# Parts of q and k go through a list in DRAM, and ScalarE issues the transfer of the maxima

### What does this kernel compute?

```python
def attention(x, wq, wk, wv, wo):            # x: layer-normed, 64 x 197 x 192, 12 heads of 16
    q, k, v = proj(wq), proj(wk), proj(wv)   # first stage: q and k are rotated after this
    score = jnp.einsum('bhqd,bhkd->bhqk', q, k) / jnp.float32(np.sqrt(dh))
    score = score + jnp.where(causal, jnp.float32(NEG), jnp.float32(0.0))
    attn = jax.nn.softmax(score, axis=-1)
    out = jnp.einsum('bhqk,bhkd->bhqd', attn, v)
    return out.transpose(0, 2, 1, 3).reshape(B, S, D) @ wo.T
```

### What was edited?

The six slots of q and k are put in another order (the same six products). Each part of q or k is now written once to a list `scratch` in DRAM (6 writes for a pair), and each slot is filled by one read of that list (12 reads for a pair); SyncE waits for the write to land before it issues the reads. ScalarE waits for the write of a part, not for the stacking of the whole pair before, before it overwrites that part. ScalarE issues the transfer of the maxima to QT itself, straight after it has copied them. SyncE's program order is rearranged to suit.

```diff
--- before.py
+++ after.py
@@ -115,7 +115,7 @@
     return range(pair_end(i - 1), pair_end(i)) if 0 <= i < PAIRS else range(0)
 
 
-def attention_phase(nc, name, x_dram, h_in, h_out, w, tables, embed, experts=None):
+def attention_phase(nc, name, x_dram, h_in, h_out, scratch, w, tables, embed, experts=None):
 
     with ExitStack() as ctx:
         def sb(n, shape, dt=F32):
@@ -193,6 +193,7 @@
         xt_ps, xs_hi, xs_lo = sem("xt_ps"), sem("xs_hi"), sem("xs_lo")
         qk_ps, rope_done, qk_done = sem("qk_ps"), sem("rope_done"), sem("qk_done")
         hi_done, rest_done, mid_done, lo_done = sem("hi_done"), sem("rest_done"), sem("mid_done"), sem("lo_done")
+        written = [sems(f"written{j}", 3) for j in range(2)]
         stacked = sems("stacked", RING)
         v_ps, v_done = sem("v_ps"), sem("v_done")
         sq_ps, max_done, nm_step, nm_done = sem("sq_ps"), sem("max_done"), sem("nm_step"), sem("nm_done")
@@ -207,9 +208,9 @@
         LN_STEPS = 3
         NM_STEPS = 4
         HI, MID, LO = range(3)
-        Q_SLOTS = (HI, MID, HI, MID, LO, HI)
-        K_SLOTS = (HI, HI, MID, MID, HI, LO)
-        STACK = 2 * 2 * SLOTS * 16
+        Q_SLOTS = (HI, HI, HI, MID, MID, LO)
+        K_SLOTS = (HI, MID, LO, HI, MID, HI)
+        STACK = 2 * SLOTS * 16
         E, PR, M, O, Y = range(5)
         STEPS = PAIRS + Y
         block = ctx.enter_context(nc.Block())
@@ -285,7 +286,7 @@
                     sp.dma_start(h_out[at:at + P], y[g][:, 0]).then_inc(y_out[g], 16)
                     sp.dma_start(h_out[at + P:at + TOK], y[g][0:T1, 1]).then_inc(y_out[g], 16)
 
-            def stack(i, j, part):
+            def write(i, j, part):
                 if i is None:
                     return
                 if part == HI:
@@ -294,17 +295,19 @@
                     sp.wait_ge(mid_done, 2 * i + j + 1)
                 else:
                     sp.wait_ge(lo_done, 2 * i + j + 1)
+                at_least(sp, stacked[i % RING], STACK * (i // RING))
+                sp.dma_start(scratch[i % RING, j, part].rearrange("e d h t -> (d h) e t"), parts[:, 2 * j:2 * j + 2, part])\
+                    .then_inc(written[j][part], 16)
+
+            def stack(i, j, part):
+                if i is None:
+                    return
+                sp.wait_ge(written[j][part], 16 * (i + 1))
                 dst = (QT, KT)[j][i % RING]
                 for slot, wanted in enumerate((Q_SLOTS, K_SLOTS)[j]):
                     if wanted == part:
-                        for e in range(2):
-                            row = slot * DH + e * (DH // 2)
-                            sp.dma_start(dst[row:row + DH // 2], parts[:, 2 * j + e, part]).then_inc(stacked[i % RING], 16)
-
-            def maxima(i, g):
-                if i is not None:
-                    sp.wait_ge(mt_done, image(i, g) + 1)
-                    sp.dma_start(QT[i % RING][SK:SK + MROWS, :, g * TOK:(g + 1) * TOK], mT[:, g]).then_inc(mrows_in[g], 16)
+                        sp.dma_start(dst[slot * DH:(slot + 1) * DH], scratch[i % RING, j, part].rearrange("e d h t -> (e d) h t"))\
+                            .then_inc(stacked[i % RING], 16)
 
             for n in range(TILE_BUFS - 1):
                 load(n)
@@ -316,21 +319,25 @@
                         load(tile_at(s, n) + TILE_BUFS - 1)
                 next_tile(0)
                 residuals(v)
+                keep(tile_at(s, 0))
+                next_tile(1)
+                write(i, 0, HI)
+                write(i, 0, MID)
                 stack(i, 0, HI)
-                maxima(o, 1)
-                keep(tile_at(s, 0))
+                write(i, 1, HI)
+                stack(i, 0, MID)
+                keep(tile_at(s, 1))
+                write(i, 0, LO)
                 stack(i, 1, HI)
-                next_tile(1)
-                stack(i, 0, MID)
+                next_tile(2)
+                write(i, 1, MID)
+                stack(i, 0, LO)
                 store(v, 0)
-                keep(tile_at(s, 1))
                 stack(i, 1, MID)
-                stack(i, 0, LO)
-                next_tile(2)
+                write(i, 1, LO)
                 next_tile(3)
+                keep(tile_at(s, 2))
                 stack(i, 1, LO)
-                maxima(m, 0)
-                keep(tile_at(s, 2))
                 store(v, 1)
                 keep(tile_at(s, 3))
             for g in range(2):
@@ -384,6 +391,7 @@
             def third_part(i, j):
                 if i is not None:
                     pool.wait_ge(mid_done, 2 * i + j + 1)
+                    at_least(pool, written[j][LO], 16 * i)
                     nc.gpsimd.tensor_tensor(parts[:, 2 * j:2 * j + 2, LO], rest[:, 2 * j:2 * j + 2],
                                             parts[:, 2 * j:2 * j + 2, MID], ALU.subtract).then_inc(lo_done, 1)
 
@@ -449,23 +457,23 @@
             def first_part(i, j):
                 if i is None:
                     return
-                if j == 0 and i > 0:
-                    act.wait_ge(stacked[(i - 1) % RING], STACK * ((i - 1) // RING + 1))
                 if rope:
+                    at_least(act, written[j][HI], 16 * i)
                     act.wait_ge(qk_done, 4 * i + 2 * j + 2)
                     nc.scalar.copy(parts[:, 2 * j:2 * j + 2, HI], qk[:, 2 * j:2 * j + 2]).then_inc(hi_done, 1)
 
             def first_part_of(i, c):
                 if i is None or rope:
                     return
-                if c == 0 and i > 0:
-                    act.wait_ge(stacked[(i - 1) % RING], STACK * ((i - 1) // RING + 1))
+                if c % 2 == 0:
+                    at_least(act, written[c // 2][HI], 16 * i)
                 act.wait_ge(qk_ps, 4 * i + c + 1)
                 nc.scalar.copy(parts[:, c, HI], ps_work[0:KC, 0:G]).then_inc(hi_done, 1)
 
             def second_part(i, j):
                 if i is not None:
                     act.wait_ge(rest_done, (2 * i + j + 1) if rope else (4 * i + 2 * j + 2))
+                    at_least(act, written[j][MID], 16 * i)
                     nc.scalar.copy(parts[:, 2 * j:2 * j + 2, MID], rest[:, 2 * j:2 * j + 2]).then_inc(mid_done, 1)
 
             def maxima(i, g):
@@ -476,6 +484,8 @@
                     m_bank = ps_front[0:MROWS * HEADS, 0:P].bitcast(BF16)
                     nc.scalar.copy(mT[:, g, T1:TOK], m_bank[:, 0:P])
                     nc.scalar.copy(mT[:, g, 0:T1], m_bank[:, P:TOK]).then_inc(mt_done, 1)
+                    act.wait_ge(mt_done, n + 1)
+                    nc.scalar.dma_start(QT[i % RING][SK:SK + MROWS, :, g * TOK:(g + 1) * TOK], mT[:, g]).then_inc(mrows_in[g], 16)
 
             def value(i, g):
                 if i is not None:
@@ -1655,6 +1665,7 @@
         return nc.dram_tensor(name, shape, F32, kind="Internal").ap()
 
     h_embed, h_attn0, h_experts, h_attn1 = (dram(n, [IMG * TOK, D]) for n in ("h_embed", "h_attn0", "h_experts", "h_attn1"))
+    scratch = nc.dram_tensor("scratch", [RING, 2, 3, 2, DH // 2, HEADS, G], BF16, kind="Internal").ap()
     rows = EXPERTS * capacity() + SPARE_TILES * TS
     sorted_x, sorted_y = dram("sorted_x", [rows, D]), dram("sorted_y", [n_tiles() * TS, D])
     tables0 = {"ident": t["ident"], "rope": t["rope"]}
@@ -1662,7 +1673,7 @@
     with ExitStack() as ctx:
         passed = [ctx.enter_context(nc.semaphore(f"passed_{e}")) for e in ("sp", "pool", "dve", "pe")]
         with nc.cleanup_on_exit():
-            attention_phase(nc, "a0", t["patches"], h_embed, h_attn0, {"tok": t["w_tok"], "qkv": t["wqkv0"], "o": t["wo0"]},
+            attention_phase(nc, "a0", t["patches"], h_embed, h_attn0, scratch, {"tok": t["w_tok"], "qkv": t["wqkv0"], "o": t["wo0"]},
                             tables0, True)
         index_all = ctx.enter_context(nc.sbuf_tensor("index_all", [P, 4 * -(-TILES // 4)], I32))
         table = ctx.enter_context(nc.sbuf_tensor("table", [1, 2, n_tiles()], I32))
@@ -1673,7 +1684,7 @@
                         {"wg": t["wg"], "bg": t["bg"], "w1": t["w1_0"], "b1": t["b1_0"],
                          "w2": t["w2_0"].rearrange("p e c n -> p e (c n)"), "b2": t["b2_0"]}, resident)
             expert_phase(nc, "e", passed, sorted_x, sorted_y, table, tables1, resident)
-        attention_phase(nc, "a1", h_attn0, h_experts, h_attn1, {"qkv": t["wqkv1"], "o": t["wo1"]}, tables1, False,
+        attention_phase(nc, "a1", h_attn0, h_experts, h_attn1, scratch, {"qkv": t["wqkv1"], "o": t["wo1"]}, tables1, False,
                         (sorted_y, index_all))
         ffn_phase(nc, "f1", passed, h_attn1, out,
                   {"w1": t["w1_1"], "b1": t["b1_1"], "w2": t["w2_1"], "b2": t["b2_1"], "alpha_e": t["alpha_e"], "alpha_r": t["alpha_r"]},
```

### Where does the old version spend its time?

The page is one execution under the profiler, slowest core; times in us unless marked ns, Lnnn a source line. Parts: engine busy times, 40 slices in busy tenths (PEclk is TensorE's granted clock), DMA queues, the critical chain, the costliest instruction groups (busy, mean ns, idle before and its releaser), DMA issues. The chain is left out here.

```text
span 3663.0 us, 73550 instructions
## 1 busy us (share of the span) xinstructions
PE 2995.6 (82%) x27030; PEld 2620.4 (72%) x27030; DVE 1906.8 (52%) x4983; ACT 1329.6 (36%) x2996; POOL 962.1 (26%) x1645
## 2 busy tenths in 40 slices
PE   4688888878887886849999748887888888859999
PEld 3576676766676765749999726666766666659999
DVE  3555565555565654743333246555565665544443
ACT  1333333333333332123333214444444444423333
POOL 3322232322322223740000133333333333100000
PEclk8899999998999996559999859998999999979999
DMA  3555555665555634321121145555555555311111
GB/s 106 93 102 111 102 106 99 105 111 99 98 108 101 109 66 145 112 80 56 58 60 53 53 76 100 102 103 101 101 103 103 107 107 104 69 54 53 45 52 39
DMA packets 378801, 325.18 MB, mean 89 GB/s; under 512 B 51203, under 2 KB 360867, under 8 KB 378499
## 3 DMA queue, kind: packets, MB, share of 16 engines
q1 hardware_dynamic: 369026, 301.78, 40.8%
q0 software_dynamic: 9472, 19.38, 1.9%
HBM read 131.36 MB, written 71.66 MB: 55 GB/s over the span
## 5 line engine op out<-in xcount | busy, mean ns | idle before, releaser
L633 DVE TENSOR_REDUCE a_mx<-a_ps_b 128x2 f32<-128x394 f32 (+1 forms) x1024 | 573.1, 566 | 520.4 <-PE a_ps_b L719 516.7
L445 ACT ACTIVATE a_probs<-a_ps_c 128x394 f32<-128x394 f32 (+1 forms) x1024 | 515.2, 504 | 798.6 <-PE a_ps_c L719 795.4
L714 PE MATMUL a_ps_c<-a_QT,a_KT 99*128 99x197 bf16 (+1 forms) x3072 | 374.0, 232 | 151.3 <-DMA a_QT<-a_mT 150.9
L759 PE MATMUL a_ps_work<-a_xs,a_wqk 128*96 128x394 f32 x1280 | 343.2, 406 | 156.5 <-DVE a_xs L598 95.0
L714 PE MATMUL a_ps_b<-a_KT,a_QT 96*128 96x197 bf16 (+1 forms) x3072 | 370.5, 231 | 24.5 <-DMA a_KT<-a_parts 19.3
L759 PEld LDWEIGHTS a_ps_work<-a_xs,a_wqk 128*96 128x96 f32 x1280 | 222.5, 189 | 226.5 <-DVE a_xs L598 110.5
L714 PEld LDWEIGHTS a_ps_c<-a_QT,a_KT 99*128 99x128 bf16 (+1 forms) x3072 | 209.4, 109 | 242.7 <-DMA a_QT<-a_mT 167.3
L387 POOL TENSOR_TENSOR a_parts<-a_rest,a_parts 96x788 bf16<-96x788 f32 x128 | 205.7, 1607 | 441.1 <-ACT a_parts L469 441.1
L719 PE MATMUL a_ps_b<-a_mask_q,a_ident_b 128*128 128x256 bf16 (+1 forms) x1024 | 311.4, 304 | 0.0
L719 PE MATMUL a_ps_c<-a_mask_k,a_ident_b 128*128 128x256 bf16 (+1 forms) x1024 | 311.0, 304 | 0.0
L714 PEld LDWEIGHTS a_ps_b<-a_KT,a_QT 96*128 96x128 bf16 (+1 forms) x3072 | 250.2, 110 | 65.8 <-DMA a_KT<-a_parts 20.2
(11 more groups left out here) (182 smaller groups left out, 5396.7 us busy)
## 6 DMA issues: line engine op xcount, KB each, us to landing
a_QT<-a_parts SPq DMA_DIRECT2D x768, 73.9 KB
a_KT<-a_parts SPq DMA_DIRECT2D x768, 73.9 KB
a_patches<-in_patches SPq DMA_DIRECT2D x99, 480.0 KB, 8.6
h_attn<-a_y SPq DMA_DIRECT2D x128, 96.0 KB
e_x<-sorted_x SPq DMA_DIRECT2D x37, 288.0 KB, 2.7
sorted_y<-e_y SPq DMA_DIRECT2D x37, 288.0 KB
f_h<-h_attn SPq DMA_DIRECT2D x33, 288.0 KB, 3.0
h_embed<-a_h SPq DMA_DIRECT2D x98, 96.0 KB, 7.1
```

Source lines behind the costliest of these rows:

```text
L445: nc.scalar.activation(dst[:, heads[0]:heads[0] + n], ps_c[k % 2][0:size, 0:n * width].rearrange("p (h q) -> p h q", h=n), ACT.Exp, scale= ...
L633: nc.vector.tensor_reduce(mx[0:size, g, t, heads[0]:heads[0] + n], ps_b[k % 2][0:size, 0:n * width].rearrange("p (h q) -> p h q", h=n), AX ...
L714: mm(bank[0:l1 - l0, n * width:(n + 1) * width], left[0:depth, hd, at + l0:at + l1], right[0:depth, hd, at + r0:at + r1], start=(n == 0), ...
L759: last = mm(ps_work[0:KC, 0:G], wqk[:, ws, c * KC:(c + 1) * KC].bitcast(F32R), xs[:, x, at:at + G].bitcast(F32R), start=(n == 0), stop=(n ...
```

### How long did it take before?

| what | value |
|---|---|
| median of 3 runs | 3672.51 us (3665.11 to 3675.55) |
| the profiled execution | 3664.86 us, span 3663.0 us |
| PE (TensorE matmul) busy | 2995.6 us, 82% |
| DVE (VectorE) busy | 1906.8 us, 52% |
| ACT (ScalarE) busy | 1329.6 us, 36% |
| POOL (GpSimd) busy | 962.1 us, 26% |
| hardware DMA queue q1 | 369026 packets, 301.78 MB, 40.8% of 16 engines' time |

### What was expected?

It took TensorE to set the pace in both attention stages, waiting for the row maxima. 3672 us less 210 gained plus 120 given back made about 3585 us, range 3470 to 3720.

### Did it help?

The edit hardly moved the run time (+0.48%).

The changed kernel takes 3680.76 us (median of 20 runs, 3668.35 to 3692.81), the kernel before 3664.87 us (20 runs, 3637.28 to 3675.55): ratio 1.0048, 95% interval 1.003 to 1.0065. It is slower by half a per cent, where a gain of 2.4% was forecast. The profiled execution took 3681.31 us.

What follows compares the result with a forecast made beforehand.

Steps and rivals of the forecast that it cites:

- the price of the second hop: Attention stages: writing parts to DRAM and reading them back leaves TensorE waiting, 1 to 2 us a step in the second.
- a gain of some 25 us: Second attention stage: TensorE's waits for the row maxima in QT go, some 25 us.
- two hops after the last part of k is ready: First-stage step: k's third part, ready at 809.4 us, is written (7.1 us) and read back (8.6), ending near 824 us.
- the price in both stages: Both attention stages: remaining waits after the second hop, slow matmuls included, give back together about 120 us.
- The gain: Both attention stages: taking the maxima transfer off SyncE's queue removes waits and slow matmuls, in full about 210 us.
- 118 us of waits: First attention stage: TensorE's waits for the maxima go, 32 steps at 3.7 us.
- about 70 us of slow matmuls: Matmuls slowed by the low clock behind each wait for the maxima: about 2 us a step, 70 us.
- 2 to 4 us a step given back: First attention stage: remaining wait after the second hop, slow matmuls included, 2 to 4 us a step.
- The strongest way to the other side: SyncE's stops end 6 us later, TensorE waits longer for stacks than for maxima: about 3780 us; slower overall given 0.21.
- ScalarE's issue would cost little: ScalarE issuing the maxima transfer itself: 0.76 us, said to fit in its idle time.

### Why was the prediction wrong?

It forecast 3585 us, faster; the kernel is 0.5% slower.

- The main cause of the measured outcome: the first attention stage gains 95 us and the second loses 113. In the second stage the last slot of k, written to DRAM and read back, lands after TensorE needs it, in nearly every step (79.9 us of waits between 2200 and 3060 us, 3.5 us each, where the maxima had cost 17.5), and behind such a wait a pair of matmuls takes 0.51 to 0.56 us in place of 0.34 (the prediction read the row of two as one matmul; the ratio is the same). The last read is late through SyncE's program order: it stops about 10 us for the second part of q while the first parts could be read back, then stops for each write of k in turn. With the first parts of q and k read back ahead of that stop, and nothing else altered, the second stage took 1118 us in place of 1227 and the kernel 3556.8 us, 3.0% faster than before.

- The step that failed was the price of the second hop in the second stage. The prediction put it at 1 to 2 us a step, slow matmuls included, against a gain of some 25 us there; the stage became 113 / 32 = 3.5 us a step longer net of any gain. The prediction had counted two hops after the last part of k is ready, in one step of the first stage, which lasts 43.4 us. It had not walked through SyncE's program: behind the 10 us stop three more, for writes of k that land in 5.0, 6.0 and 4.1 us, hang on one another before the last read, and a step of the second stage leaves no room for them (32.5 us between two projections before, 37.1 in the change). In its sum it also took 120 us for the price in both stages, where its own figures for a step give 96 to 192 over 32 steps.

- The gain was mis-sized too. The prediction credited the move of the maxima to ScalarE with 118 us of waits and about 70 us of slow matmuls in the first stage and some 25 us in the second. With that move alone the first stage gained 29 us and the second nothing (1123 us against 1114): in the first, waits of 74.3 us for the stacked slots took the place of those for the maxima, since the slots had been landing almost as late.

- That the first stage came out as forecast was luck. After 2 to 4 us a step given back, the prediction's figures leave a net gain of about 90 us there; 95 were measured. But the move of the maxima alone brings 29 of them, and the list alone, with the maxima on SyncE, 10. It takes both; by which part of the list's code the slots come in time there is not shown.

- The strongest way to the other side was named rightly (SyncE's chain of stops ends late, and TensorE waits longer for the stacks than it had for the maxima), but priced at 3780 us, with no stage named. It happened in the second stage alone.

- That ScalarE's issue would cost little was judged rightly, though it does not all fall in ScalarE's idle time: an issue takes 0.73 us in the median, and ScalarE's next work waited for it 58 times, 46.9 us in all. TensorE's waits for ScalarE's probabilities in the value product (`a_ps_o`) stayed at 1.2 us. With the maxima back on SyncE and the list kept, the second stage was longer still, 1261 us.

- What stays open: why one write takes twice as long to land as another. In the second stage of the change the write of q's second part, which follows the long stop, landed in a median of 2.8 us, and that of k's second part, right behind three reads and a load, in 5.5. The reads just ahead of it are not shown to be the reason: with this write issued ahead of the three reads and nothing else altered, it landed in 5.4 us, and the kernel took 3585.76 us, 95 less than the change, with the write issued 3.7 us sooner in the step read and the last read 1.8 us sooner in the median. With the first parts read back ahead of the long stop, it landed in 3.4 us. The Trainium skill, "DMA: Bandwidth & Descriptors", section "Anatomy of one DMA — SWDGE (gpsimd) path", states for transfers issued by GpSimd a fixed cost of about 2.0 us, most of it the receipt of the write, and the bytes at 436 GB/s; for the 147.8 KB of a write that makes an estimate of 2.35 us. The writes here are issued by SyncE: the quickest landed in 2.0 us, below the estimate, and their median of 4.4 us is nearly twice as long.

### What carries over to other kernels?

A wait that a trace names can hide a second one that ends almost as late; before counting its removal as a gain, look up when the next operand of the same engine arrives. When one hop becomes two on a queue whose issuer stops for each landing, walk through that issuer's program stop by stop against the shortest step, and issue whatever is ready before stopping for what is not: here 2.7 us of the last read's issue time in a 37 us step went with the difference between 0.5% slower and 3.0% faster.

### What was not expected of the hardware?

- A transfer inside SBUF to 8 partitions cost SyncE about 0.71 us to issue (six in 4.29 us, the row below, from before), a read of twice the bytes from the list to 16 partitions 0.46 (three in 1.37 us, after). So the list takes less of SyncE's issue time, though it adds the stops:

```profile
800.83 4.29 SPq L302 DMA_DIRECT2D a_KT<-a_parts  x6
```

- The queue moved 358.08 MB in place of 301.78 in fewer packets (308738 in place of 369026), and a patch load, the same 480 KB, landed in a median of 4.3 us in place of 8.6 (below, after):

```profile
a_patches<-in_patches SPq DMA_DIRECT2D x99, 480.0 KB, 4.3
```

The list brings this, not the move of the maxima: with the maxima alone moved, the median was still 8.6 us, with the list alone 4.0. Whether it is the packet count or something else about the list was not tested by itself.
